# An attention kernel's opening in another order, with layer 0's value bias as bf16 rows

## The edit

- The mask's load goes from SyncE's queue to ScalarE's; layer 0's value weights and the bias row, copied to 128 rows on the host, come in one load on SyncE's queue (`first_v`).
- The value bias is split into three bf16 parts, laid in rows 0 to 31, 32 to 63 and 64 to 127 of `lay_bias` by six GpSimd operations; a bf16 product with a column that has ones in rows 0, 32 and 64 adds them up in PSUM.
- Eight warm-up products instead of five stand in front of the first scores; no values are projected before the second scores; the first two rounds of TensorE and ScalarE are written out by hand in a new order, with the keys and queries of tile 3 early and the values of tiles 2 and 3 late.
- VectorE takes tile 1's values out of PSUM; in its rounds the residual goes ahead of the reciprocal, and the moments ahead of the division. On VectorE the mask is laid after the first keys are spread.
- The projected value biases of the later layers go into `ot_bank`, are copied by ScalarE and added by GpSimd, where VectorE added them out of a score bank.

The diff, cut to its core:

```diff
-        w_v0 = sb("w_v0", [P, D])
+        first_v = sb("with_w_v0", [P, D + P])
+        w_v0, bias_row = first_v[:, 0:D], first_v[:, D:D + P]
...
-        lay_bias = sb("lay_bias", [P, P])
+        lay_bias = sb("lay_bias", [P, P], BF16)
+        part_rows = sb("part_rows", [P, 1], BF16)
+        bias_left = sb("bias_left", [P, 2, P])
+        b_v_rows = sb("b_v_rows", [P, ATTN - 1, D])
...
-            if g.n in (1, 2):
-                return (ot_bank if g.n == 1 else tail_bank)[:, 2 * P:3 * P]
+            if g.n < 4:
+                return [ot_bank[:, 2 * P:3 * P], tail_bank[:, 2 * P:3 * P], ot_bank[:, 2 * P:3 * P],
+                        ot_bank[:, 3 * P:4 * P]][g.n]
             return proj_bank[:, 2 * P:3 * P]
...
-            sp.dma_start(mask_i[:, :], a["mask"].rearrange("(t q) -> t q", q=P)).then_inc(mask_loaded, 16)
             sp.dma_start(first_q[:, :], a["first_q"]).then_inc(first_q_loaded, 16)
             load_turned(0)
+            sp.dma_start(first_v[:, :], a["first_v"]).then_inc(first_v_loaded, 16)
...
+                elif g.n == 4:
+                    pe.wait_ge(q_ready, 4)
+                elif g.n > 4:
+                    pe.wait_ge(v_ready, g.n)
...
+                if g.n in (0, 2, 3):
                     last.then_inc(first_queries, 1)
             def project_values(g):
                 if g.n == 0:
-                    pe.wait_ge(w_v0_loaded, 16)
+                    pe.wait_ge(first_v_loaded, 16)
+                    pe.wait_ge(k_ready, 2)
                 elif g.n == 1:
-                    pe.wait_ge(k_ready, 2)
+                    pe.wait_ge(q_ready, 3)
                 last = nc.tensor.matmul(v_at(g), kv_in(g), w_of(g, 2), start=True, stop=g.layer > 0)
                 if g.layer == 0:
                     if g.n == 0:
-                        pe.wait_ge(b_v_loaded, 16)
-                    last = nc.tensor.matmul(v_at(g), ident[:, 0:1].to_broadcast([P, P]), lay_bias[:, :],
+                        pe.wait_ge(part_rows_set, 4)
+                        pe.wait_ge(bias_parts, 6)
+                    last = nc.tensor.matmul(v_at(g), part_rows[:, :].to_broadcast([P, P]), lay_bias[:, :],
                                             start=False, stop=True)
                 last.then_inc(projected, 1)
...
-                pe.wait_ge(v_ready, max(g.n, 1) + 1)
+                if g.n == 1:
+                    pe.wait_ge(v_ready, 4)
+                else:
+                    pe.wait_ge(v_ready, g.n + 1)
                 if g.n:
                     pe.wait_ge(ot_copied, g.n)
+                if g.n == 3:
+                    pe.wait_ge(b_v_copied, 1)
                 if g.n >= G - 3:
                     pe.wait_ge(f_copied, min(g.n - G + 5, 3))
...
-                pe.wait_ge(shift_ready[0], 4)
                 for n in range(ATTN - 1):
-                    last = nc.tensor.matmul(score_banks[:, 0, 2 * P + n * P:2 * P + (n + 1) * P],
+                    last = nc.tensor.matmul(ot_bank[:, 2 * P + n * P:2 * P + (n + 1) * P],
                                             b_v(n + 1).to_broadcast([P, P]), w_o[:, n, :], start=True, stop=True)
...
             project_keys(Tile(0))
             warm_up(3)
             project_queries(Tile(0))
-            warm_up(5)
+            warm_up(8)
             score(Tile(0))
             project_keys(Tile(1))
             project_queries(Tile(1))
             project_keys(Tile(2))
             pe.wait_ge(ident_set, 1)
-            project_values(Tile(0))
             turn_scores(Tile(0), 0)
             score(Tile(1))
             project_queries(Tile(2))
+            project_values(Tile(0))
+            turn_scores(Tile(0), 1)
             project_values(Tile(1))
+            project_keys(Tile(3))
+            project_queries(Tile(3))
+            turn_scores(Tile(1), 0)
+            score(Tile(2))
+            weigh_values(Tile(0))
+            turn_scores(Tile(1), 1)
             project_values(Tile(2))
-            turn_scores(Tile(0), 1)
-            for i in range(1, FFN_AT):
+            project_values(Tile(3))
+            for i in range(2, FFN_AT):
                 if not exists(i + 3):
                     f_turn(0)
...
+                weigh_values(Tile(i - 1))
                 if i == 3:
                     project_b_v()
-                score(Tile(i + 1))
-                weigh_values(Tile(i - 1))
                 if exists(i - 2) and Tile(i - 2).layer:
                     turn_attn(Tile(i - 2))
...
                     act.wait_ge(f_turned, 4)
+                elif g.n == 0:
+                    act.wait_ge(projected, 4)
+                elif g.n == 2:
+                    act.wait_ge(b_v_projected, 1)
                 if G - 1 > g.n >= TILES + 1:
...
                     .then_inc(ot_copied, 1)
+            def copy_b_v():
+                nc.scalar.activation(b_v_rows[:, :, :].rearrange("p n d -> p (n d)"), ot_bank[:, 2 * P:4 * P], ACT.Copy)\
...
             act.dma_start(first_k[:, :], a["first_k"]).then_inc(first_k_loaded, 16)
-            act.dma_start(w_v0[:, :], a["weights"][:, 0:D]).then_inc(w_v0_loaded, 16)
-            act.wait_ge(lay_zeroed, 1)
-            act.dma_start(lay_bias[0:1, :], a["b_v0"].rearrange("(a n) -> a n", a=1)).then_inc(b_v_loaded, 16)
+            act.dma_start(mask_i[:, :], a["mask"].rearrange("(t q) -> t q", q=P)).then_inc(mask_loaded, 16)
...
             take_queries(Tile(1))
             take_keys(Tile(2))
+            exponentials(Tile(0), 0)
+            take_queries(Tile(2))
+            exponentials(Tile(0), 1)
             take_values(Tile(0), 0)
             take_values(Tile(0), 1)
-            exponentials(Tile(0), 0)
-            take_queries(Tile(2))
-            take_values(Tile(1), 0)
-            take_values(Tile(1), 1)
-            for i in range(1, FFN_AT):
-                exponentials(Tile(i - 1), 1)
+            take_keys(Tile(3))
+            take_queries(Tile(3))
+            exponentials(Tile(1), 0)
+            exponentials(Tile(1), 1)
+            copy_ot(Tile(0))
+            take_values(Tile(2), 0)
+            take_values(Tile(2), 1)
+            take_values(Tile(3), 0)
+            take_values(Tile(3), 1)
+            for i in range(2, FFN_AT):
+                if i > 2:
+                    exponentials(Tile(i - 1), 1)
                 if exists(i - 4):
                     norm(Tile(i - 4))
...
-            def add_b_v():
-                dve.wait_ge(b_v_projected, 1)
-                dve.wait_ge(shifts_added, 1)
-                old = wide[:, R_OUT:R_OUT + ATTN - 1, :].rearrange("p n d -> p (n d)")
-                nc.vector.tensor_tensor(old, score_banks[:, 0, 2 * P:4 * P], old, ALU.add).then_inc(rows_ready, 1)
+            def take_second_values():
+                g = Tile(1)
+                dve.wait_ge(projected, 2)
+                dve.wait_ge(v_ready, 1)
+                dve.wait_ge(v_ones, 2)
+                for b in range(2):
+                    for e in range(2):
+                        last = nc.vector.tensor_scalar(head_values(g, b, e), values(g, b, e), 0.0, None, ALU.max)
+                last.then_inc(v_ready, 1)
...
+            spread_first_keys()
             lay_mask()
-            spread_first_keys()
             for i in range(0, G):
                 maxima(Tile(i))
-                if i == 4:
-                    add_b_v()
                 shift(Tile(i), 0)
                 shift(Tile(i), 1)
+                if i == 1:
+                    take_second_values()
+                if exists(i - 3):
+                    attn_residual(Tile(i - 3))
                 if exists(i - 2):
                     invert(Tile(i - 2))
                 if exists(i - 3):
-                    attn_residual(Tile(i - 3))
+                    moments(an, i - 3)
                 if exists(i - 2):
                     normalise(Tile(i - 2))
-                if exists(i - 3):
-                    moments(an, i - 3)
                 if exists(i - 4):
...
+            def lay_bias_parts():
+                pool.wait_ge(first_v_loaded, 16)
+                nc.gpsimd.tensor_copy(lay_bias[:, :], bias_row).then_inc(bias_parts, 1)
+                pool.wait_ge(bias_parts, 1)
+                nc.gpsimd.tensor_tensor(bias_left[:, 0, :], bias_row, lay_bias[:, :], ALU.subtract)\
+                    .then_inc(bias_parts, 1)
+                pool.wait_ge(bias_parts, 2)
+                nc.gpsimd.tensor_copy(lay_bias[32:64, :], bias_left[32:64, 0, :]).then_inc(bias_parts, 1)
+                nc.gpsimd.tensor_copy(lay_bias[64:P, :], bias_left[64:P, 0, :]).then_inc(bias_parts, 1)
+                pool.wait_ge(bias_parts, 4)
+                nc.gpsimd.tensor_tensor(bias_left[64:P, 1, :], bias_left[64:P, 0, :], lay_bias[64:P, :],
+                                        ALU.subtract).then_inc(bias_parts, 1)
+                pool.wait_ge(bias_parts, 5)
+                nc.gpsimd.tensor_copy(lay_bias[64:P, :], bias_left[64:P, 1, :]).then_inc(bias_parts, 1)
```

(73 more changed lines are left out.)

## The program it belongs to

```
q = relu(queries @ Wq + bq); k = relu(keys @ Wk + bk); v = relu(values @ Wv + bv)   # layer 0
scores = where(mask, q k^T / sqrt(8), 1e-9);  o = softmax(scores) v
x = layernorm(o + queries)
x = layernorm(tgt + mha(tgt, tgt))      # layer 1; mha has biases and an output projection wo, bo
x = layernorm(x + mha(x, src))          # layer 2
x = layernorm(x + relu(x @ w1 + b1) @ w2 + b2)
```

## Baseline

| | before |
|---|---|
| time, median of 3 runs | 118.36 us (118.23 to 118.38) |
| the profiled execution, time | 119.52 us |
| the profiled execution, span of the slowest core (core 2) | 117.7 us |
| span of the other cores | 115.6 to 116.4 us |
| TensorE busy | 109.6 us (93%) |
| VectorE busy | 98.6 us (84%) |
| ScalarE busy | 93.3 us (79%) |
| GpSimd busy | 80.7 us (69%) |

### Profiler output for the unedited kernel

How to read it: one execution, slowest core, us unless ns; L and a number is a source line. 1 busy time by engine, 2 the same in 40 slices (tenths; PEclk the granted TensorE clock), 3 DMA queues, 4 the chain that set the end, 5 groups by cost and what they waited for, 6 DMA issues and landing times.

```text
span 117.7 us, 4941 instructions; the slowest of 8 cores (115.6 to 117.7 us)
## 1 busy us (share of the span) xinstructions
PE 109.6 (93%) x1796; PEld 90.1 (77%) x1796; DVE 98.6 (84%) x252; ACT 93.3 (79%) x302; POOL 80.7 (69%) x186
## 2 busy tenths in 40 slices
PE   6799988999999999999999999999999999999920
PEld 6667856976778777779877888777898789999920
DVE  5235846989999999999999999999999984977991
ACT  2326688889999999999999999999988868687700
POOL 5208042576888889988979787887878334989661
PEclk9999999999999999999999999999999999999997
DMA  5799940000000000000000000000000000000121
GB/s 67 193 255 271 272 151 4 8 0 6 3 0 8 0 6 0 8 0 6 0 6 0 6 0 6 6 0 6 0 6 3 6 0 6 3 25 22 31 58 45
DMA packets 3833, 4.38 MB, mean 37 GB/s; under 512 B 345, under 2 KB 3042, under 8 KB 3810
## 3 DMA queue, kind: packets, MB, share of 16 engines
q1 hardware_dynamic: 3520, 3.87, 12.3%
q10 hardware_dynamic: 290, 0.21, 0.6%
HBM read 3.55 MB, written 0.52 MB: 35 GB/s over the span
## 4 chain that ended last, share of the span: by engine, by line
PE 75%; POOL 7%; DVE 5%; issue 4%; DMA 3%; ACT 3%; POOLq 1%; SPq 0%; ACTq 0%; DVEq 0%
PE pt_bank L423 19%; PE score_banks L409 13%; PE ot_bank L439 11%; PE proj_bank L366 5%; PE proj_bank L389 4%; PE tail_bank L453 4%; PE proj_bank L374 4%; DMA with_w_q<-first_q 3%; PE ot_bank L463 3%; PE tail_bank L472 3%; PE proj_bank L350 2%; ACT Vx L672 2%; POOL f_rstd L998 2%; PE proj_bank L506 2%; POOL a_rstd L998 1%
## 5 line engine op out<-in xcount | busy, mean ns | idle before, releaser
L989 POOL TENSOR_TENSOR Kx<-KT,own_head 128x256 f32<-128x256 f32 x47 | 28.7, 630 | 18.5 <-ACT KT L649 17.8
L808 DVE TENSOR_REDUCE row_max<-score_banks 128x16 f32<-128x1024 f32 x24 | 29.1, 1211 | 7.3 <-PE score_banks L409 7.1
L816 DVE TENSOR_TENSOR shifted<-score_banks,row_max 128x512 f32<-128x512 f32 x48 | 30.9, 686 | 0.8
L423 PE MATMUL pt_bank<-ident,shifted 128*128 128x128 f32 x192 | 29.5, 276 | 0.6 <-ACT PT L681 0.6
L681 ACT ACTIVATE PT<-pt_bank 128x512 f32<-128x512 f32 x48 | 28.9, 603 | 1.2 <-PE pt_bank L423 1.1
L423 PEld LDWEIGHTS pt_bank<-ident,shifted 128*128 128x128 f32 x192 | 21.7, 141 | 2.2 <-issue 0.9
L672 ACT ACTIVATE Vx<-proj_bank 64x64 f32<-64x64 f32 x88 | 19.6, 223 | 1.0 <-PE proj_bank L393 0.2
L439 PEld LDWEIGHTS ot_bank<-PT,Vx 128*18 128x18 f32 x768 | 11.2, 97 | 8.8 <-issue 8.6
L409 PE MATMUL score_banks<-Kx,QT 32*64 32x256 f32 x384 | 17.0, 409 | 0.1
L439 PE MATMUL ot_bank<-PT,Vx 128*18 128x64 f32 x768 | 15.4, 221 | 0.0
L998 POOL TENSOR_TENSOR a_rstd<-a_var_eps,neg_half 128x1 f32<-128x1 f32 x24 | 13.6, 568 | 2.0
(11 more groups left out here) (123 smaller groups left out, 215.4 us busy)
## 6 DMA issues: line engine op xcount, KB each, us to landing
wide_rows<-wide SPq DMA_DIRECT2D x1, 704.0 KB, 11.2
xcT<-turned SPq DMA_DIRECT2D x1, 512.0 KB, 6.9
state<-x SPq DMA_DIRECT2D x2, 256.0 KB, 10.6
w<-weights SPq DMA_DIRECT2D x2, 256.0 KB, 10.1
out<-state SPq DMA_DIRECT2D x8, 64.0 KB, 1.5
w_kqv<-weights SPq DMA_DIRECT2D x1, 384.0 KB, 11.4
xcT<-turned SPq DMA_DIRECT2D x1, 256.0 KB, 4.8
with_w_k<-first_k ACTq DMA_DIRECT2D x1, 137.0 KB, 2.5
```

The lines of the kernel that those rows point to most:

```text
L423: last = nc.tensor.transpose(pt_bank[:, c * P:(c + 1) * P], shifted[:, g.par, h, 2 * c:2 * c + 2, :], ident[:, :])
L808: nc.vector.tensor_reduce(row_max[:, g.par, :, :].rearrange("p g (r h) -> p (g r) h", h=OWN), every, AX.X, ALU.max).then_inc(max_ready, 1)
L816: nc.vector.tensor_tensor(shifted[:, g.par, h, :, :].rearrange("p (r h) k -> p r h k", h=OWN), scores(h), top.to_broadcast([P, 2, OWN, S]) ...
L989: last = nc.gpsimd.tensor_tensor(Kx[:, g.par, b, :, :], keys, own, ALU.mult)
```

## Expected

The prediction took the whole pipeline, not one engine, to bound the kernel. Gains of 0.6 + 0.4 + about 0.1 us, 1.1 in all, were to take 118.36 to about 117.3 us, range 116.2 to 118.4.

## Timing with the edit

The kernel now needs 3.3% more time.

| | before | after |
|---|---|---|
| time, median | 118.37 us (4 runs, 118.23 to 120.55) | 122.38 us (4 runs, 122.0 to 129.71) |
| ratio to before | | 1.0332, 95% interval 1.0275 to 1.0389 |
| the profiled execution, time | 119.52 us | 122.0 us |
| its span, slowest core | 117.7 us (core 2) | 120.0 us (core 3) |
| its spans, other cores | 115.6 to 116.4 us | 116.0 to 117.9 us |

The change costs 4.0 us. The runs of 129.71 us after, in which cores of both dies were longer at a lower clock, and of 120.55 us before are left out of the ratio.

What follows compares the result with a forecast made beforehand.

Steps and rivals of the forecast that it cites:

- The first query load ahead of the mask, 0.2 us gained: Opening: query load issued ahead of the mask load, not 0.40 us behind; warm-up products eat half, some 0.2 us left.
- Second and third scores 1 to 2 us earlier, the fifth 0.6 us: TensorE's early tiles: moved value products and copies bring scores forward 1 to 2 us; ScalarE's backlog leaves the fifth 0.6.
- Bias product from 0.22 to 0.06 us: TensorE's bias product, eight times 0.16 us shorter: 1.3 us of work, of which 0.4 us was counted.
- GpSimd's six bias operations end before the second keys need it: Opening, GpSimd: the new chain of six small bias-row operations should end before the second keys need it; no size given.
- The projected bias of the later layers: ScalarE: an added copy of the projected bias, counted with its backlog; fifth score about 0.6 us earlier, not 2.
- The other side, 119.0 us: Opening: TensorE pauses delay its faster level, or GpSimd's bias chain holds second keys; backlog stays; about 119.0 us, slower 0.14.
- slower: Whole kernel: the outcome that the change loses time, chance 0.14, against 0.74 for faster by over 0.2%.

## Review

### Why the prediction was wrong

**Main cause.** VectorE lays the mask behind the spreading of the first keys. TensorE's first query product is followed by the mask product, which therefore waits 0.7 to 1.1 us on every core; the first scores start at 6.5 us instead of 5.7 on a core whose keys come in time, and some cores miss the rise of TensorE's clock to the faster level. The level is read from the 16 products of a tile's scores: 1.16 us at the slow one, 0.69 at the fast one. With the mask laid first again, and nothing else touched, the changed kernel took 120.05 us instead of 122.38; with that exchange alone the kernel before took 119.47 instead of 118.47. Over the profiled executions of all eight kernels, 13 of 32 cores have their first scores in 1.16 us where the mask is laid late, 3 of 32 where it is laid first (two more take 0.98 and 1.05 us). In one execution of the changed kernel with its mask load back in front, a core at the slow level through the opening needed 119.8 us and one at the fast level 116.0 us, with the same start times up to the mask product.

The second cause is that nothing fills TensorE's pauses between first and second scores. With one tile's value products put back there, and nothing else touched, the kernel took 120.68 us, 1.7 less. The two overlap. With the mask's load and its laying both put back the kernel took 119.91 us, and with the value products as well 119.24: undone first, the mask's laying brings 2.3 us and the value products 1.7; undone last, the mask's load and laying bring 1.4 us and the value products 0.7, the latter near the noise. The last 0.8 us against the kernel before was located by no run. It goes with a clock that falls back after it had risen: in six of nine executions of that last kernel the slowest core shows a mean granted clock of 0.974 to 0.983, where no core of the kernel before, in the executions that the ratios count, is under 0.987; its three other executions took 118.4 to 118.79 us.

**The first query load ahead of the mask, 0.2 us gained.** Wrong, and this is the step that failed. It asked only when the queries land. The product that they feed is followed by one that needs the mask, and only then does ScalarE take the queries; the diff had put the mask behind an operation that waits for the first keys. What that does to TensorE's first scores was put at nothing, and it cost 2.3 us. VectorE laid the mask at 3.04 us before, on core 0, and at 5.14 us after, at 5.1 to 6.0 us over all cores:

```profile
3.04 0.20 DVE L896 TENSOR_SCALAR lay_masks<-mask_i 8x128 bf16<-8x128 int32 x1
```

And the earlier query load took from the key load: keys were projected at 3.5 us on all cores before, at 3.5 to 4.35 us after. That race cost 0.6 us at most (121.75 us with the load order restored), and nothing measurable once the mask was early.

**Second and third scores 1 to 2 us earlier, the fifth 0.6 us.** Right in part, and only where the clock stays up. On core 0 of the two profiled executions the second scores start at 10.01 us instead of 9.69, so 0.3 us later, the third at 13.48 instead of 14.34, the fourth at 17.43 instead of 18.78, the fifth at 21.94 instead of 22.71. The late start of the first scores took the gain of the second; ScalarE's backlog gave back about what was expected. The forecast was worked out from core 2, which had run its first scores at the slow level before the change.

**Bias product from 0.22 to 0.06 us.** Its size was right: 0.06 us at the fast level, 0.11 at the slow one. What of it reaches the end cannot be told apart: core 0's span is 116.0 us instead of 116.4.

**GpSimd's six bias operations end before the second keys need it.** Wrong. On core 0 after the change they run from 6.10 to 8.46 us, and the second keys are ready for GpSimd at 8.03. With the first scores late this is hidden behind VectorE; with the mask laid first it is what TensorE waits for ahead of the second scores (1.16 us on one core).

**The projected bias of the later layers.** Its copy on ScalarE was counted, its addition, which GpSimd now does ahead of a tile's normalisation, was not priced. The chain of work on core 0 after, ahead of its seventh scores at 29.27 us (start, us, what):

```profile
26.97 0.69 POOL wide_rows L1091
...
28.05 0.57 POOL a_rstd L1045
...
28.72 0.28 POOL a_shift L1053
...
29.02 0.02 ACT state L742
```

The addition (L1091) pushes GpSimd's roots back; ScalarE stands still 0.77 us until the tile's shift (28.72) and TensorE then waits 0.48 us for its exponentials. Busy time in the stretch from 28 us, core 0 before and then after (length, then TensorE, its weight loads, VectorE, ScalarE, GpSimd, clock, DMA share, GB/s):

```profile
28.00:36.00 8.00, 7.97 (x142) 6.27 (x141) 7.81 (x18) 7.70 (x24) 7.06 (x17) 1.00 0.02 4
28.00:36.00 8.00, 7.40 (x136) 5.59 (x135) 7.41 (x17) 7.12 (x24) 7.15 (x17) 1.00 0.02 4
```

TensorE is busy 7.40 of 8.00 us instead of 7.97. From the seventh to the eighth scores it takes 4.1 us instead of 3.5, and the lead over the kernel before falls from 0.7 to 0.1 us. That the addition is the reason is read from the trace; no run moved it alone.

**The other side, 119.0 us.** This was the way seen in which the change could lose: new pauses of TensorE before the second scores delay its faster clock, or GpSimd's bias chain holds the second keys. Its mechanism was half right. Both pauses are there, but the larger one is before the first scores, and the price was too low: a core that stays at the slow level loses 3.8 us, and in each of the three executions of the changed kernel that the ratio counts, one of the eight cores had a span of 120.0 us or more. The small chance given to "slower" (0.14) was the second mistake: before the change one core of the profiled execution, held back 0.7 us by its query load, had already run its first scores in 1.16 us and ended at 117.7 us.

### What to carry to other kernels

When a load or a small constant is moved in an opening, follow every input of the first product that needs it, through the engine that lays it and what that engine now does first. Before the clock is up, price a pause of TensorE by what it does to the level of the next stretch, not by its own length, and read all cores: the time is the slowest one's. In this kernel it paid to keep work between the first products, even work that could run later.

### What was not expected of the hardware

Pauses of 0.7 us before the first scores, or two of 0.8 to 1.2 us before the second ones, went with a slow stretch of 3 to 11 us on some cores and not on others at the same times. In the eight profiled executions no core whose first query product was at or near the fast level (0.44 to 0.66 us instead of 0.72 to 0.80) had slow first scores, even over a wait of 1.08 us for the mask.

The granted clock of the profile shows one of the two losses only. It reads 1.00 in the windows of core 3, after, up to 15.60 us although its score products took 1.16 us instead of 0.69: before a core's first rise the level had to be read from the durations. Where the clock had risen and fell back, it reads near a half. Core 2 after, its second scores in the timeline and the same stretch as a window (columns as above):

```profile
10.33 1.14 PE L421 MATMUL score_banks<-Kx,QT 32*64 32x256 f32 x16 [0.17 <-issue]
...
10.30:11.40 1.10, 1.07 (x16) 0.34 (x16) 0.00 (x0) 0.49 (x1) 1.07 (x2) 0.56 0.89 186
```

In these runs the mean clock of the slowest core tells the two apart: 119.8 to 119.9 us at 0.998 with the mask's load alone put back (in the profiled one slow until about 17 us, without a fall), 117.8 to 118.8 us at 0.981 or 0.982 with the mask laid first (in the profiled one risen and fallen back).

Laying the mask, 8 rows of 128, took 0.20 us before and 0.63 us after on every core. It now runs beside GpSimd's spreading of the first keys, and ends 0.08 us behind it on both cores looked at (5.69 and 5.77 us on core 0, 6.55 and 6.63 us on core 3). The Trainium skill, "SBUF — State Buffer", section "Who interferes with whom", says that VectorE's copies and tensor-scalar operations can take the ports that it shares with GpSimd, and that whichever engine begins first then keeps them for its whole instruction. The trace agrees with the waiting; which mode the operation ran in, no run here shows. The lengthening, 0.43 us, is part of the 0.7 to 1.1 us that TensorE waits; what it is worth alone, no run shows.
